# Lead score rows moved into the middle of a projection output and ahead of VectorE's guard, with an earlier load of the third unit's queries

**Trace summary.** The page is one execution under the profiler, slowest core; times in us unless marked ns, Lnnn a source line. Parts: engine busy times, 40 slices in busy tenths (PEclk is TensorE's granted clock), DMA queues, the critical chain, the costliest instruction groups (busy, mean ns, idle before and its releaser), DMA issues.

```text
span 2488.1 us, 33170 instructions
## 1 busy us (share of the span) xinstructions
PE 2373.5 (95%) x12408; PEld 963.2 (39%) x12408; DVE 1791.6 (72%) x2294; ACT 1592.3 (64%) x2057; POOL 972.0 (39%) x537
## 2 busy tenths in 40 slices
PE   5997899999999999995999999999999999999998
PEld 3442233333333333322444444444444444444444
DVE  7775577777777777753547777777777777777777
ACT  6772477777777777783126666666665566666664
POOL 0000189999999999994002222221001222222000
PEclk9998799999999999996999999999999999999999
DMA  5110155555555555554121111113113211114111
GB/s 191 55 54 1 56 82 84 83 85 87 90 87 86 82 86 89 83 77 108 63 89 35 34 37 49 34 34 110 43 34 135 68 34 51 35 34 171 49 35 68
DMA packets 179852, 174.66 MB, mean 70 GB/s; under 512 B 87586, under 2 KB 127394, under 8 KB 179702
## 3 DMA queue, kind: packets, MB, share of 16 engines
q1 hardware_dynamic: 117430, 150.62, 19.3%
q0 software_dynamic: 62272, 22.03, 11.4%
HBM read 160.08 MB, written 65.45 MB: 91 GB/s over the span
## 4 chain that ended last, share of the span: by engine, by line
PE 87%; DVE 4%; ACT 4%; issue 2%; DMA 1%; POOL 1%; SPq 1%; DVEq 0%; ACTq 0%; POOLq 0%
PE ps L1419 31%; PE ps L1435 16%; PE ps L1291 10%; PE ps L1264 10%; PE ps L1280 8%; PE ps L1303 4%; PE ps L1399 4%; PE ps L1242 3%; ACT zone L671 1%; DVE zone L978 1%; ACT zone L637 1%; POOL zone L532 1%; DVE zone L894 0%; ACT zone L683 0%; DMA zone<-in_L_attn_o_weight_dram 0%
## 5 line engine op out<-in xcount | busy, mean ns | idle before, releaser
L1419 PE MATMUL ps<-xT,zone 128*128 128x512 f16 x3584 | 774.6, 379 | 3.6 <-DVE zone L1183 2.7
L993 DVE TENSOR_REDUCE zone<-ps 128x1 f32<-128x512 f32 x1024 | 638.4, 683 | 176.7 <-PE ps L1264 176.7
L742 ACT ACTIVATE zone<-ps,sm 128x512 f32<-128x512 f32 x1024 | 626.3, 690 | 185.8 <-PE ps L1280 183.6
L532 POOL TENSOR_TENSOR zone<-zone 128x1024 f32<-128x1024 f32 x256 | 633.2, 2583 | 213.3 <-ACT zone L742 140.4
L1160 DVE TENSOR_SCALAR ps<-ps,zone_c 128x1024 f32<-128x1024 f32 x392 | 506.8, 1293 | 161.4 <-PE ps L1419 159.3
L810 ACT ACTIVATE ps<-ps,zone_c 128x1024 f32<-128x1024 f32 x392 | 426.5, 1088 | 261.0 <-PE ps L1419 259.3
L1419 PEld LDWEIGHTS ps<-xT,zone 128*128 128x128 f16 x3584 | 350.2, 98 | 427.3 <-DVE zone L1183 4.2
L1264 PE MATMUL ps<-zone 96*128 96x512 f16 x1024 | 390.8, 385 | 29.1 <-DVE zone L993 27.0
L1280 PE MATMUL ps<-zone 98*128 98x512 f16 x1024 | 388.4, 383 | 4.0 <-ACT zone L742 4.0
L1435 PE MATMUL ps<-zone 128*128 128x512 f16 x1792 | 387.1, 379 | 0.0
L1171 DVE TENSOR_SCALAR ps<-ps,zone_c 128x1024 f32<-128x1024 f32 x216 | 279.2, 1293 | 93.0 <-PE ps L1435 92.9
(11 more groups left out here) (131 smaller groups left out, 1264.2 us busy)
## 6 DMA issues: line engine op xcount, KB each, us to landing
zone<-dequantised SPq DMA_DIRECT2D x84, 512.0 KB, 3.6
dequantised<-zero_points SPq DMA_DIRECT2D x84, 256.0 KB, 4.1
zone<-zone SPq DMA_DIRECT2D x384, 32.0 KB, 2.3
zone<-_attn_hidden_states_dram SPq DMA_DIRECT2D x16, 512.0 KB, 7.9
zone<-inverse_sums SPq DMA_DIRECT2D x128, 64.0 KB, 2.2
attention<-zone SPq DMA_DIRECT2D x32, 256.0 KB, 2.0
xT<-attention SPq DMA_DIRECT2D x4, 2048.0 KB, 12.0
dequantised<-in_L_ffn_gate_w_dram POOLq DMA_DIRECT2D x28, 256.0 KB, 6.2
```

The source lines that it names most:

```text
L532: nc.gpsimd.tensor_tensor(duo[n % 3], prob[:, prob_slot(e), :], prob[:, prob_slot(e + 2), :], add).then_inc(s["sum_ok"], 1)
L742: A(prob[:, prob_slot(e), m % 2 * 512:(m % 2 + 1) * 512], ps[:, 3 + m % 3, :], ACT.Exp, scale=gam[:, 0:1]).then_inc(s["exp_ok"], 1)
L993: V.tensor_reduce(mxs[:, u % 2, half, i % 16:i % 16 + 1], ps[:, (2 * i + half) % 3, :], AX, amax).then_inc(s["max_ok"], 1)
L1419: last = MM(ps[:, 4 * s2 + 2 * m + c, :], ring[:, buf, m * H + g * P:m * H + (g + 1) * P], xT[:, hf, part, g, c * 512:(c + 1) * 512], star ...
```

**Old kernel.**

| what | value |
|---|---|
| median of 3 runs | 2475.96 us (2475.41 to 2477.09) |
| profiled execution, its own time | 2489.87 us |
| its span in the profile | 2488.1 us |
| mean granted TensorE clock | 0.978 of full speed |
| PE busy | 2373.5 us, 95% |
| DVE busy | 1791.6 us, 72% |
| ACT busy | 1592.3 us, 64% |
| POOL busy | 972.0 us, 39% |

**Reference program.**

```python
def bitnet_linear(x, weight, scale_param):
    s = jnp.maximum(jnp.mean(jnp.abs(weight), axis=1), 1e-08)
    y = jnp.einsum('bsi,oi->bso', x, jnp.sign(weight / s[:, None]))
    y = y * (s * scale_param)[None, None, :]
    return jnp.nan_to_num(y, nan=0.0, posinf=1000000.0, neginf=-1000000.0)

# x is (2, 1024, 1024); 32 heads of 32, 8 key/value heads
xn = _layernorm(x)
q, k, v = bitnet_linear(xn, q_weight, q_scale), ...   # k, v repeated 4 times over the heads
scores = jnp.einsum('bhqd,bhkd->bhqk', q, k) / np.sqrt(HEAD_DIM)
attn = jax.nn.softmax(scores, axis=-1)
out = jnp.einsum('bhqk,bhkd->bhqd', attn, v)
x = x + bitnet_linear(out, o_weight, o_scale) + ffn(xn)   # ffn: dequantise, silu(gate) * up, down
```

**Change tried.** Each place in `EARLY_ROWS` now has a third number: 0 is a row whose two score matmuls stand behind the eighth of the output's sixteen matmuls, 1 a row behind the output. Outputs with two rows have one of each; outputs with one row have it in the middle. The rows and outputs are the same ones, 23 rows in all. VectorE takes the maxima of both rows of output p ahead of the guard of output p; before, it took them ahead of the guard of output p + 1. The transpose of the first unit's maxima stands behind output 7 instead of 9, and their split ahead of the guard of output 9 instead of 11. The third slot of the query staging and the three buffers of GpSimd's pair sums (`duo`) change places in SBUF, and the queries of unit 2 are loaded right behind those of units 0 and 1, without waiting for the second store of keys and values. `row_scores` and `maxima_rows` are defined further up, with no change but the staging's index.

```diff
--- before.py
+++ after.py
@@ -41,15 +41,13 @@
     return 8 * u + 2 * j + hp
 
 
-EARLY_ROWS = {(2, 10): 1, (2, 11): 1}
-EARLY_ROWS.update({(3, p): 2 if p < 9 else 1 for p in range(12)})
-EARLY = sum(EARLY_ROWS.values())
-
-
-def early_rows(c, p):
-
-    n = sum(k for at, k in EARLY_ROWS.items() if at < (c, p))
-    return range(n, n + EARLY_ROWS.get((c, p), 0))
+
+EARLY_ROWS = [(2, 10, 0), (2, 11, 0)] + [(3, p, h) for p in range(9) for h in range(2)] + [(3, p, 0) for p in range(9, 12)]
+EARLY = len(EARLY_ROWS)
+
+
+def early_row(c, p, h):
+    return [EARLY_ROWS.index((c, p, h))] if (c, p, h) in EARLY_ROWS else []
 
 
 def prob_slot(e):
@@ -173,13 +171,13 @@
         vz = view(zone_b, 0, 4096).rearrange("p (g k d) -> p g k d", g=16, k=8)
         kz = view(zone_b, 16, 4096, f16).rearrange("p (n h c) -> p n h c", n=4, h=2)
 
-        qst = view(zone_b, 0, 3072, f16).rearrange("p (n h c) -> p n h c", n=3, h=4)
+        qst = [view(zone_b, kb, 1024, f16).rearrange("p (h c) -> p h c", h=4) for kb in (0, 4, 20)]
         kst = view(zone_b, 16, 1024, f16).rearrange("p (n c) -> p n c", n=2)
         prob = view(zone_b, 24, 8192).rearrange("p (n c) -> p n c", n=8)
         num = view(zone_b, 56, 1024).rearrange("p (n c) -> p n c", n=2)
         den = view(zone_b, 60, 1024).rearrange("p (n c) -> p n c", n=2)
         vst = view(zone_b, 68, 512).rearrange("p (n k d) -> p n k d", n=2, k=8)
-        duo = [view(zone_b, kb, 1024) for kb in (20, 64, 12)]
+        duo = [view(zone_b, kb, 1024) for kb in (64, 70, 8)]
         zone_d = zone_b[:, 74 * 256:75 * 256]
         mxs = zone_d[:, 0:64].rearrange("p (n h c) -> p n h c", n=2, h=2)
         mtop = zone_d[:, 64:80]
@@ -315,7 +313,7 @@
                 g, c0, buf = u // 2, 512 * (u % 2), u % 3
                 for part, to in ((0, 0), (1, 32), (0, 64)):
                     for h in range(4):
-                        sp.dma_start(qst[to:to + 32, buf, h, :], qz[32 * h:32 * h + 32, g, part, c0:c0 + 512]
+                        sp.dma_start(qst[buf][to:to + 32, h, :], qz[32 * h:32 * h + 32, g, part, c0:c0 + 512]
                                      ).then_inc(s[f"q_in{buf}"], 16)
 
             def load_k(g):
@@ -329,7 +327,7 @@
             def load_m(u):
                 sp.wait_ge(s["mrow_ok"], u + 1)
                 for part in range(2):
-                    sp.dma_start(qst[96 + part:97 + part, u % 3, :, :].rearrange("a h (q c) -> a (h q) c", q=4),
+                    sp.dma_start(qst[u % 3][96 + part:97 + part, :, :].rearrange("a h (q c) -> a (h q) c", q=4),
                                  mrow[:, u % 2, part, :]).then_inc(s[f"m_in{u % 3}"], 16)
 
             def store_kv(b):
@@ -363,6 +361,7 @@
             load_k(0)
             load_q(0)
             load_q(1)
+            load_q(2)
             load_k(1)
             load_m(0)
             sp.wait_ge(s["lq_ok"], 40)
@@ -370,8 +369,6 @@
             sp.wait_ge(s["v_out"], 8)
             load_v(0)
             store_kv(1)
-            sp.wait_ge(s["kv_out"], 64)
-            load_q(2)
 
             def preset_weights(n):
                 t, m = n // 3, n % 3
@@ -1024,18 +1021,16 @@
                             normalise((i + 2, i + 3))
                         elif 6 <= p < 10:
                             low(i + p - 6)
-                    for r in early_rows(c, p - 1) if p else ():
+                    for r in early_row(c, p, 0) + early_row(c, p, 1):
                         row_max(r)
                         if r == 15:
                             top_max(0)
-                    if (c, p) == (3, 11):
+                    if (c, p) == (3, 9):
                         split_rows(0)
                     guard_output(c, p)
                     if p >= 3:
                         tail(c, p - 1)
                 tail(c, 11)
-                for r in early_rows(c, 11):
-                    row_max(r)
 
             for i in range(EARLY, LEAD):
                 row_max(i)
@@ -1228,6 +1223,24 @@
                     last = TR(bank16(turn_bank(i) + 1)[:, t * P:(t + 1) * P], lst[:, i % 2, t * P:(t + 1) * P], id16[:])
                 last.then_inc(s["xl_pe"], 1)
 
+            def row_scores(i, half):
+                u = i // 16
+                if i % 16 == 0 and half == 0:
+                    pe.wait_ge(s[f"q_in{u % 3}"], 192 * (u // 3 + 1))
+                    if u % 2 == 0:
+                        pe.wait_ge(s[f"k_in{u // 2 % 2}"], 48 * (u // 4 + 1))
+                c = 2 * i + half
+                if c >= 3:
+                    pe.wait_ge(s["max_ok"], c - 2)
+                MM(ps[:, c % 3, :], qst[u % 3][0:96, i % 16 // 4, i % 4 * P:(i % 4 + 1) * P],
+                   kst[0:96, u // 2 % 2, half * 512:(half + 1) * 512], start=True, stop=True).then_inc(s["s_pe"], 1)
+
+            def maxima_rows(u):
+                pe.wait_ge(s["top_ok"], u + 1)
+                if u >= 2:
+                    pe.wait_ge(s["evd_ok"], u - 1)
+                TR(ps[0:16, 7, 0:P], mtop, id32[:]).then_inc(s["m_pe"], 1)
+
             def project(c, p):
                 n, b2, s2, f = 12 * c + p, c // 2, c % 2, QKV[p]
                 if c == 0:
@@ -1242,6 +1255,10 @@
                         last = MM(ps[:, output_bank(n), :], wT[:, kt, f * P:(f + 1) * P],
                                   xT[:, b2, part, kt, s2 * 512:(s2 + 1) * 512],
                                   start=(kt == 0 and part == 0), stop=(kt == KT - 1 and part == 1))
+                    if kt == 3:
+                        for r in early_row(c, p, 0):
+                            row_scores(r, 0)
+                            row_scores(r, 1)
                 last.then_inc(s["qkv_pe"], 1)
 
             def turn_values(c):
@@ -1251,24 +1268,6 @@
                     for t in range(4):
                         last = TR(ps[:, 6 + fv, t * P:(t + 1) * P], rv2[:, fv, t * P:(t + 1) * P], id32[:])
                     last.then_inc(s["v_pe"], 1)
-
-            def row_scores(i, half):
-                u = i // 16
-                if i % 16 == 0 and half == 0:
-                    pe.wait_ge(s[f"q_in{u % 3}"], 192 * (u // 3 + 1))
-                    if u % 2 == 0:
-                        pe.wait_ge(s[f"k_in{u // 2 % 2}"], 48 * (u // 4 + 1))
-                c = 2 * i + half
-                if c >= 3:
-                    pe.wait_ge(s["max_ok"], c - 2)
-                MM(ps[:, c % 3, :], qst[0:96, u % 3, i % 16 // 4, i % 4 * P:(i % 4 + 1) * P],
-                   kst[0:96, u // 2 % 2, half * 512:(half + 1) * 512], start=True, stop=True).then_inc(s["s_pe"], 1)
-
-            def maxima_rows(u):
-                pe.wait_ge(s["top_ok"], u + 1)
-                if u >= 2:
-                    pe.wait_ge(s["evd_ok"], u - 1)
-                TR(ps[0:16, 7, 0:P], mtop, id32[:]).then_inc(s["m_pe"], 1)
 
             def key_scores(m):
                 e, a = m // 2, m % 2
@@ -1278,7 +1277,7 @@
                 if m >= 3:
                     pe.wait_ge(s["exp_ok"], m - 2)
                 MM(ps[:, 3 + m % 3, :], kst[0:98, u // 2 % 2, kt * P:(kt + 1) * P],
-                   qst[0:98, u % 3, 2 * hp + a, :], start=True, stop=True).then_inc(s["st_pe"], 1)
+                   qst[u % 3][0:98, 2 * hp + a, :], start=True, stop=True).then_inc(s["st_pe"], 1)
 
             def values(u, kt):
                 pe.wait_ge(s["exp_ok"], 2 * (16 * u + 2 * kt + 2))
@@ -1332,10 +1331,10 @@
                             turn_high(i + p - 6)
                         elif p == 10:
                             turn_low(i + 3)
-                    for r in early_rows(c, p):
+                    for r in early_row(c, p, 1):
                         row_scores(r, 0)
                         row_scores(r, 1)
-                    if (c, p) == (3, 9):
+                    if (c, p) == (3, 7):
                         pe.wait_ge(s["v_out"], 2 * NC)
                         maxima_rows(0)
```

**Predicted.** It took TensorE, idling for VectorE in the last chunk's projection, as the bound, with VectorE just the longer afterwards. Savings of 38 us, 2, and about 4 for queries, sum 44, less 1, gave 2433 us, range 2426 to 2448.

**After the run.** Run time went down by 1.5%.

| | before | after |
|---|---|---|
| median | 2476.53 us (2475.41 to 2484.01, 4 runs) | 2444.53 us (2444.22 to 2444.87, 4 runs) |
| ratio after / before | | 0.9849, 95% interval 0.9825 to 0.9872 |
| profiled execution, its own time | 2489.87 us | 2444.22 us |
| span in the profile | 2488.1 us | 2442.4 us |
| mean granted clock of that execution | 0.978 | 0.986 |

The 191.26 us of the kernel after is worked out: the row at 189.53 us holds the last eight matmuls of one output and the first eight of the next, and half of the 3.46 us to the row behind it is 1.73.

What follows compares the result with a forecast made beforehand.

Steps and rivals of the forecast that it cites:

- 53.5 us: Last chunk's projection: eight outputs 36 us, three with one row 12, value transposes 1, last guard, tail and rows 4.5.
- VectorE the longer: Per output with two rows, last chunk: VectorE needs 4.5 us, TensorE 4.3, so TensorE idles some 0.25 us.
- The queries: Third unit's queries loaded early: the 2.04 us wait ends, and about 2 us of slow matmuls around it go.
- The step that failed: Whole kernel: savings sum to 44 us, less 1 for small waits, giving 2433 us.
- the chunk's 38 us: Last chunk, 198.21 us to first key score at 289.67: 91.5 us before, 53.5 after, so 38 less.
- the longer wait, 2.90 instead of 2.24 us: Fourth score matmul behind an output: wait 2.24 us at 2.4 GHz, 2.90 us where the granted clock sits at 1.2 GHz.
- The prediction's way to be slower: Last chunk: both rows find banks unread, nine outputs hold two 2.90 us waits at 1.2 GHz; 2502 us, slower 0.03.
- The clock that would stay down: Last chunk: clock still falls for six outputs, each 8.5 us instead of 4.5, 24 us back; no separate chance given.

**Why the prediction was right on the mechanism and too large in size.**

**The main cause.** TensorE runs ahead into three PSUM banks and then needs a row maximum. VectorE works in program order, and the maxima stood behind the guard, which itself waits for ScalarE. The change puts them ahead of it. TensorE's waits for VectorE in the fourth chunk fell from 27.0 to 4.0 us. With only VectorE's order changed and both score rows left behind the output, the kernel took 2447.8 us; with only the placement changed it took 2492.8 us, against 2476.5 to 2481.9 for the kernel before and 2444.5 with both. All of these but the kernel before have the third unit's queries loaded early, which alone is worth 3 to 6 us, and the earlier transpose of the first unit's maxima and the new buffer places, which were not undone alone. The order is the cause; the placement is worth 3 us on top of it, and does harm without it. In the Trainium skill, Perfetto Trace Analysis, section Tensor Engine Instruction (MATMUL, LD_WEIGHTS), VectorE, ScalarE and GpSimd are said to be strictly first in, first out. The trace agrees: in the kernel with the placement alone, the matmul's 3.33 us of wait end 0.73 us after the reductions begin, although the scores that the first of them reads had been there since before the guard.

**Where the time would go.** The prediction gave 53.5 us from the second output of the chunk to the first key score. It took 248.23 - 196.13 = 52.1 us. It called VectorE the longer, with 4.5 us an output against TensorE's 4.3, and expected TensorE to idle 0.25 us an output. That was the wrong way round, with little harm: TensorE takes 4.32 us an output and VectorE's own work 4.22. Guard and tail shrink from 2.05 to 1.85 us once ScalarE is not waited for, and four reductions in a row take up 2.39 us before the guard begins (4.22 less 1.83), while the 2.47 us that the prediction added are their length with the end of the last one, which overlaps the guard. No wait of TensorE was left from 196 us until the last rows of the chunk, at 244 us.

**The queries.** Forecast for the early load of the third unit's queries: the wait of 2.04 us gone and 2 us of slow matmuls around it. That came true: from the first key score to the end the trace of before has 2198.4 us and the trace of after 2194.2, 4.2 less, and where the wait was the granted clock rose from 0.79 (304 to 312 us) to 1.00 (262 to 276 us). With the load put back alone the kernel took 2450.2 us (2447.9 to 2453.6), 5.7 more by the medians, with a wait of 3.12 us. The slow matmuls at the very start of the steps are another stretch, and they stayed: the clock of its first 14 us was 0.80 and is 0.76.

**The step that failed** is the sum's last one. It took 43 us (38 and 2 in the chunk, 4 for the queries, less 1) from the median of 2476, but they were read from a trace whose own execution had taken 2489.87 us. Trace against trace the forecast was good: 43 us forecast, 45.7 measured. Median against median it was 32.0, so 2433 us were forecast and 2444.5 measured; only the range, 2426 to 2448, held it. The term that was too large for a usual execution is the chunk's 38 us, by the slow clock in it. In the profiled execution six outputs of the chunk ran at 1.2 GHz for most of their length, 5.30 to 6.35 us instead of 3.62, 15 us in all. With the waits filled by matmuls of no use, the clock stayed at 2.4 GHz in all but one output, the chunk fell from 98.2 to 84.2 us at the same 27 us of wait and filling, and the profiled execution took 2476.6 us. So an execution of the old kernel near 2476 us is, by all signs, one in which the clock costs little: its recorded mean clock was 0.984 or 0.985, where executions of 2485 to 2489 us had 0.978 to 0.981. No trace of such a short execution was taken; how many of its outputs ran slowly is therefore inferred, not shown. Of the 32 us, 23 are the waits and some 4 the queries. That leaves 5, and they are an estimate: a wait costs some 0.18 us more than its idle time (an output of 4.32 us took 6.74 with a wait of 2.24), 2 us for the ten waits that are gone, and about 3 us would be the slow clock that the usual execution has.

**A reading that was wrong without harm.** The prediction tied the longer wait, 2.90 instead of 2.24 us, to the slow clock. It belongs to the tail: from output 3 on VectorE has a tail behind each guard (behind output 3 the value transposes take up 0.88 us of the wait and leave 2.03). At 2.4 GHz the wait is the same: 2.90 us behind an output of 3.62 us in a second trace of the kernel before, and 2.91 us with the waits filled (1.73 us of matmuls of no use and 1.18 of idle time).

**The rivals.** The prediction's way to be slower was that both rows of an output wait, 2502 us. That did not happen, but the placement alone is slower too, by one longer wait an output and not by two: 2492.8 us, since a row in the middle holds two of the three banks and VectorE comes back to them only behind the guard. The clock that would stay down (24 us back) did not: granted 1.00 from 184 to 248 us.

**On the clock.** The slow stretch of the kernel before followed outputs in which TensorE stood still 2.0 to 2.2 us of some 7, and it ended, in both traces of that kernel, with the last output that such a wait goes before: the next one took 3.61 us again. The Trainium skill, TensorE: Matmul & The Clock Gate, section A second HAM failure mode: psum-queue depth-cycling, tells of a kernel whose short idle times between groups of matmuls, while it cycles through PSUM banks, let the clock swing between its two levels. The trace of the kernel before agrees, with six slow outputs (16 matmuls in 5.30 to 6.35 us, not 3.62), and the filled kernel shows the idle time to be the cause.

**What to carry to other kernels.**

When an engine waits for a buffer, look at what the engine that frees it does first: here the reduction was ready to run and stood behind work that waited for a third engine, and moving it ahead gave, with one earlier load that is worth 3 to 6 us, 29 of 32 us, while spreading the matmuls without that move cost 14. Before a saving read from a trace is taken from a median, compare the profiled execution's own time and clock with the median; where they differ, ask which part of the saving the usual execution does not have. A wait repeated in every iteration may cost more than its length, as the clock can fall with it.

**What the runs showed of the hardware.**

- The same kernel ran in 2475 to 2489 us on one chip, with mean granted clocks from 0.985 down to 0.978, while the kernel without the repeated waits stayed within 2443.0 to 2444.9 us. With the repeated idle times of 2.0 to 2.9 us the time itself is uncertain by 0.5%; with seven of them filled by matmuls it spread over 2472.0 to 2479.8 us.
- Eight matmuls of no use in each of seven waits made the kernel 0.3% faster (ratio 0.997, 0.9954 to 0.9986).
- A guard and tail of three VectorE operations took 2.05 us when the second waited 0.35 us for ScalarE, and 1.85 us when nothing was waited for.
